# Masks kept as bfloat16 after the first pair of heads, and the first float16 part cast on GpSimd

## The diff under test

In the first pair of heads GpSimd makes the masks as before, and then stores each finished mask (128 x 4096, bfloat16) to a scratch tensor in DRAM. From the last round of the first pair on, the masks are loaded from there, straight into `mask`, in two halves per block, by the SyncE queue; GpSimd makes no more masks, and the adjacency isn't read again. The places of the loads in the queue's list change too. The cast of the first float16 part moves from ScalarE to GpSimd, just ahead of the subtraction that makes the second part, in all pairs.

```diff
--- before.py
+++ after.py
...
         self.adj_in = [sem(f"adj_in{k}") for k in range(PARTS)]
         self.part_made = sem("part_made")
         self.diag_done = sem("diag_done")
-        self.mask_ready = sem("mask_ready")
+        self.mask_ready = [sem(f"mask_ready{b}") for b in range(QB)]
+        self.mask_stored = [sem(f"mask_stored{b}") for b in range(QB)]
         self.masked = sem("masked")
 
 
...
     sp.dma_start(sh.stage[k][:], adj_rows[g, b, :, k * part:(k + 1) * part]).then_inc(sh.adj_in[k], 16)
 
 
+def load_mask(sp, sh, masks, n, g, b, k, first=False):
+
+    half = sh.mask[0].shape[1] // 2
+    S_ROW = 2 * half // BANK
+    if first:
+        sp.wait_ge(sh.mask_stored[b], 16 * masks.shape[0])
+        sp.sem_inc(sh.sp_held, 1)
+    sp.wait_ge(sh.masked, 2 * QB * S_ROW * (n - 1) + ((QB + b) * S_ROW + (k + 1) * (S_ROW // 2)))
+    sp.sem_inc(sh.sp_held, 1)
+    cols = slice(k * half, (k + 1) * half)
+    sp.dma_start(sh.mask[b][:, cols], masks[g, b, :, cols]).then_inc(sh.mask_ready[b], 16)
+
+
 def make_part(nc, pool, sh, n, b, k):
 
     part = sh.stage[0].shape[1]
     S_ROW = PARTS * part // BANK
     pool.wait_ge(sh.adj_in[k], 16 * (QB * n + b + 1))
     if due(n):
+        pool.wait_ge(sh.mask_stored[b], 16 * n)
 
         pool.wait_ge(sh.masked, 2 * QB * S_ROW * (n - 1) + ((QB + b) * S_ROW + (k + 1) * (part // BANK)))
     pool.sem_inc(sh.pool_held, 1)
...
                             ALU.add, ALU.mult).then_inc(sh.part_made, 1)
 
 
-def mend_diagonal(nc, pool, sh, n, g, b):
+def finish_mask(nc, pool, sh, masks, n, g, b):
 
     diag = sh.mask[b][:, bass.ds(g * QB * P + b * P, P)]
     done = DIAG * (QB * n + b)
...
     nc.gpsimd.tensor_scalar(sh.over[:], sh.over[:], 0.0, None, ALU.max).then_inc(sh.diag_done, 1)
     pool.wait_ge(sh.diag_done, done + 2)
     pool.sem_inc(sh.pool_held, 1)
-    nc.gpsimd.tensor_tensor(diag, diag, sh.over[:], ALU.subtract).then_inc(sh.mask_ready, 1)
+    nc.gpsimd.tensor_tensor(diag, diag, sh.over[:], ALU.subtract).then_inc(sh.mask_ready[b], 32)
+    pool.wait_ge(sh.mask_ready[b], 32 * (n + 1))
+    pool.sem_inc(sh.pool_held, 1)
+    pool.dma_start(masks[g, b], sh.mask[b][:]).then_inc(sh.mask_stored[b], 16)
 
 
 def in_turn(tiles, blocks):
...
             for b in range(QB):
                 for k in range(PARTS):
                     make_part(nc, pool, sh, 0, b, k)
-                mend_diagonal(nc, pool, sh, 0, 0, b)
+                finish_mask(nc, pool, sh, scr["mask"], 0, 0, b)
 
         @block.sync
         def _(sp):
...
                     if then is not None:
                         then(n)
 
-            def round_(i, p, g, new_v=False, nxt=None, new_k=False, first=False):
+            def round_(i, p, g, new_v=False, nxt=None, new_k=False, first=False, made=False, first_load=False):
+
 
                 def next_adj(b, k):
-                    if nxt is not None:
+                    if made:
                         load_adj(sp, sh, adj_rows, i + 1, nxt[1], b, k)
 
-                def last_loads(n):
+                def next_mask(b, k):
+                    if nxt is not None and not made:
+                        load_mask(sp, sh, scr["mask"], i + 1, nxt[1], b, k, first=first_load and k == 0)
+
+                def second_row_loads(n):
+                    if n % 2 == 1:
+                        next_mask(0, n // 2)
+                    if n == 3:
+                        next_adj(1, 0)
+
+                def third_row_loads(n):
                     if n > 0:
                         next_adj(1, n)
+                    if n == 2:
+                        next_mask(1, 0)
                     if new_k:
                         load_k(i, nxt[0], (2 * n, 2 * n + 1))
 
...
                     load_q(sp, sh, scr["q"], scr["qx"], nxt[0], nxt[1], 0)
                     if new_k:
                         load_cross(nxt[0], 0)
-                turn_row(i, 1)
-                next_adj(1, 0)
-                turn_row(i, 2, last_loads)
+                turn_row(i, 1, second_row_loads)
+                turn_row(i, 2, third_row_loads)
                 if new_v:
                     reload_v(i, p, 1)
                     sp.wait_ge(y_made, 2 * i)
                     sp.sem_inc(sp_held, 1)
                     load_wo(p)
+                next_mask(1, 1)
 
             load_wo(0)
             for h in range(2):
                 load_v(0, h)
-            round_(0, 0, 0, nxt=(0, 1), first=True)
-            round_(1, 0, 1, nxt=(0, 2))
+            round_(0, 0, 0, nxt=(0, 1), first=True, made=True)
+            round_(1, 0, 1, nxt=(0, 2), made=True)
             with sp.Fori(2, GROUPS - 1) as g:
-                round_(g, 0, g, nxt=(0, g + 1))
-            round_(GROUPS - 1, 0, GROUPS - 1, nxt=(1, 0), new_k=True)
+                round_(g, 0, g, nxt=(0, g + 1), made=True)
+            round_(GROUPS - 1, 0, GROUPS - 1, nxt=(1, 0), new_k=True, first_load=True)
             with sp.Fori(1, PAIRS - 1) as p:
                 round_(p * GROUPS, p, 0, new_v=True, nxt=(p, 1))
                 with sp.Fori(1, GROUPS - 1) as g:
...
             def tiles(t):
                 return t.rearrange("(g b p) o -> g p b o", b=QB, p=P)
 
-            def second_parts(r, u):
-
+            def split_row(r, u):
+
+                h, b = u // QB, u % QB
                 for k in range(2):
+                    cols = slice(k * PIECE, (k + 1) * PIECE)
+                    pool.wait_ge(f_done, 2 * (ROWS * r) + (2 * u + k + 1))
+                    if due(2 * r + h):
+
+                        pool.wait_ge(f_in[b][k], 32 * (2 * r + h))
+                    pool.sem_inc(sh.pool_held, 1)
+                    nc.gpsimd.tensor_scalar(part[0][u % 2][:, cols], row_f[u % 2][:, cols], 1.0, None, ALU.mult)\
+                        .then_inc(first_done, 1)
                     pool.wait_ge(first_done, 2 * (ROWS * r) + (2 * u + k + 1))
-                    cols = slice(k * PIECE, (k + 1) * PIECE)
+                    pool.sem_inc(sh.pool_held, 1)
                     nc.gpsimd.tensor_tensor(part[1][u % 2][:, cols], row_f[u % 2][:, cols], part[0][u % 2][:, cols],
                                             ALU.subtract).then_inc(second_done, 1)
 
...
                 for k in parts:
                     make_part(nc, pool, sh, i + 1, b, k)
 
-            def round_(i, g, before=None, keep=True, norming=False, masks=True, scoring=True, first=False):
+            def round_(i, g, before=None, keep=True, norming=False, masks=False, scoring=True, first=False):
 
                 if not first:
-                    second_parts(i - 1, 3)
+                    split_row(i - 1, 3)
                     if not norming:
                         load_total(i - 1, g, before)
                 if scoring:
-                    second_parts(i, 0)
+                    split_row(i, 0)
                 if norming:
                     normalise(i - 2, g - 1)
                     load_total(i - 1, g, before)
...
                 if masks:
                     make_parts(i, 0, (0,))
                 if scoring:
-                    second_parts(i, 1)
+                    split_row(i, 1)
                 if masks:
                     make_parts(i, 0, (1, 2, 3))
-                    mend_diagonal(nc, pool, sh, i + 1, (i + 1) % GROUPS, 0)
+                    finish_mask(nc, pool, sh, scr["mask"], i + 1, i + 1, 0)
                 if scoring:
-                    second_parts(i, 2)
+                    split_row(i, 2)
                 if masks:
                     make_parts(i, 1, (0, 1, 2, 3))
-                    mend_diagonal(nc, pool, sh, i + 1, (i + 1) % GROUPS, 1)
+                    finish_mask(nc, pool, sh, scr["mask"], i + 1, i + 1, 1)
                 if not first:
                     add_y(i - 1, 1)
                     if keep:
...
 
             y_tiles = scr["y"].rearrange("g b p o -> g p b o")
             nc.gpsimd.memset(eps[:], EPS).then_inc(eps_set, 1)
-            round_(0, None, first=True)
-            round_(1, 0, tiles(x))
-            with pool.Fori(2, GROUPS + 1) as i:
-                round_(i, i - 1, tiles(x))
+            round_(0, None, masks=True, first=True)
+            round_(1, 0, tiles(x), masks=True)
+            with pool.Fori(2, GROUPS - 1) as i:
+                round_(i, i - 1, tiles(x), masks=True)
+            round_(GROUPS - 1, GROUPS - 2, tiles(x))
+            round_(GROUPS, GROUPS - 1, tiles(x))
             with pool.Fori(GROUPS + 1, NORMED + 1) as i:
                 round_(i, (i - 1) % GROUPS, y_tiles)
             round_(NORMED + 1, 0, y_tiles, keep=False)
-            with pool.Fori(NORMED + 2, ROUNDS - 1) as i:
+            with pool.Fori(NORMED + 2, ROUNDS) as i:
                 round_(i, i - (NORMED + 1), y_tiles, keep=False, norming=True)
-            round_(ROUNDS - 1, GROUPS - 2, y_tiles, keep=False, norming=True, masks=False)
-            round_(ROUNDS, GROUPS - 1, y_tiles, keep=False, norming=True, masks=False, scoring=False)
```

(17 more changed lines are left out.)

## The program it belongs to

```python
def _layernorm(x, axis=-1, eps=1e-05): ...

adj = jnp.maximum(adjacency_matrix, jnp.eye(n))          # n = 4096
keys    = jnp.einsum('nj,hjk->hnk', x, Wks)              # 8 heads, key size 64
queries = jnp.einsum('nj,hjk->hnk', x, Wqs)
values  = jnp.einsum('nj,hjk->hnk', x, Wvs)
atts = jnp.einsum('hqk,hmk->hqm', queries, keys) / key_dim ** 0.5
atts = softmax(atts - 1e+16 * (1.0 - adj)[None], axis=-1)
y = jnp.einsum('hqm,hmk,hko->qo', atts, values, Wo)
out = _layernorm(x + y)                                  # 4096 x 256, float32
```

## Where the time went without the edit

| | |
|---|---|
| median of 3 runs | 3388.9 us (3388.25 to 3389.1) |
| the profiled execution | 3395.22 us, its span 3393.7 us |
| mean granted TensorE clock | 0.922 |

### Its profile

One profiled execution on the slowest core, in us unless ns is written; L12 is line 12 of the kernel. 1 busy time (PEld: TensorE's weight loads), 2 busy tenths in 40 slices (PEclk: granted clock), 3 DMA queues, 4 the chain that ended last, 5 costly groups with the idle time before them and its releaser, 6 DMA issues.

```text
span 3393.7 us, 79108 instructions
## 1 busy us (share of the span) xinstructions
PE 2871.9 (85%) x19430; PEld 2186.8 (64%) x19430; DVE 2201.8 (65%) x6108; ACT 2542.3 (75%) x4198; POOL 2083.7 (61%) x1714
## 2 busy tenths in 40 slices
PE   7968988889888988889877988889888788887887
PEld 4426766667666766667666766667666666665666
DVE  4446766667666766667756766667666666666665
ACT  3547877788777877788767877788777777777776
POOL 0016676666766666676666676666756666666665
PEclk7989999999999999999998999999989899889899
DMA  5899988889899988889999988889899777777775
GB/s 162 296 327 193 208 191 195 189 191 210 197 224 230 209 194 193 191 194 202 201 211 234 207 188 196 193 193 210 192 222 234 170 173 173 177 168 165 168 173 106
DMA packets 1265356, 674.38 MB, mean 199 GB/s; under 512 B 1108896, under 2 KB 1175456, under 8 KB 1263520
## 3 DMA queue, kind: packets, MB, share of 16 engines
q1 hardware_dynamic: 1253920, 636.17, 82.5%
q0 software_dynamic: 11392, 37.76, 3.6%
HBM read 338.17 MB, written 62.91 MB: 118 GB/s over the span
## 4 chain that ended last, share of the span: by engine, by line
PE 26%; POOL 18%; SPq 16%; DMA 13%; issue 13%; ACT 3%; DVE 2%; POOLq 1%; DVEq 0%; ACTq 0%
SPq L642 13%; DMA stage<-in_adj_dram 9%; POOL part L723 9%; PE ps_s L822 6%; PE ps_s L827 5%; PE ps_t L843 5%; PE ps_oy L876 4%; POOL mask L97 3%; DMA out_dram<-total 2%; PE ps_oy L852 2%; PE ps_oy L861 2%; SPq L85 2%; POOL total L739 2%; DMA total<-y_scr 2%; ACT row_f L921 1%
## 5 line engine op out<-in xcount | busy, mean ns | idle before, releaser
L822 PE MATMUL ps_s<-k_sb,q_sb 128*128 128x512 f32 x2048 | 1053.2, 514 | 445.9 <-DVE ext L1023 400.5
L723 POOL TENSOR_TENSOR part<-row_f,part 128x1024 f16<-128x1024 f32 x512 | 1083.9, 2139 | 67.5 <-ACT part L936 65.0
L1023 DVE CUSTOM_DVE_ANT_0 row_f<-ps_s,mask 128x512 f32<-128x512 f32 x1024 | 697.5, 686 | 561.8 <-POOL part L723 403.2
L97 POOL TENSOR_SCALAR mask<-stage 128x1024 bf16<-128x1024 f32 x512 | 530.8, 1043 | 747.5 <-DMA stage<-in_adj_dram 511.9
L944 ACT CAST high_w<-ps_t 128x512 fp32r<-128x512 f32 x1024 | 594.7, 581 | 357.2 <-PE ps_t L843 354.9
L1023 DVE CUSTOM_DVE_ANT_0 row_t<-ps_s,mask 128x512 f32<-128x512 f32 x1024 | 694.3, 687 | 245.8 <-PE ps_s L827 234.8
L827 PE MATMUL ps_s<-kx_sb,qx_sb 128*128 128x256 bf16 x4096 | 849.9, 291 | 0.0
L876 PE MATMUL ps_oy<-turned,vf_sb 128*128 128x256 f16 x4096 | 814.7, 283 | 24.8 <-DMA turned<-part 24.8
L1043 DVE TENSOR_TENSOR low_w<-ps_t,high_w 128x512 bf16<-128x512 f32 x1024 | 704.5, 688 | 159.6 <-ACT high_w L944 153.9
L921 ACT ACTIVATE row_f<-row_f,nmax 128x1024 f32<-128x1024 f32 x512 | 589.1, 1151 | 246.2 <-DVE nmax L1035 246.0
L822 PEld LDWEIGHTS ps_s<-k_sb,q_sb 128*128 128x128 f32 x2048 | 413.2, 202 | 527.2 <-DVE ext L1023 458.7
(11 more groups left out here) (77 smaller groups left out, 1728.0 us busy)
## 6 DMA issues: line engine op xcount, KB each, us to landing
stage<-in_adj_dram SPq DMA_DIRECT2D x512, 512.0 KB, 5.3
turned<-part SPq DMA_TRANSPOSE x1024, 3.8
y_scr<-total POOLq DMA_DIRECT2D x48, 256.0 KB, 2.6
total<-y_scr POOLq DMA_DIRECT2D x48, 256.0 KB, 3.4
q_scr<-high SPq DMA_DIRECT2D x32, 256.0 KB, 2.3
q_sb<-q_scr SPq DMA_DIRECT2D x128, 64.0 KB, 4.9
qx_sb<-qx_scr SPq DMA_DIRECT2D x256, 32.0 KB, 4.2
v_scr<-v_hl SPq DMA_DIRECT2D x16, 512.0 KB, 3.6
```

The lines of the kernel that those rows point to most:

```text
L97: nc.gpsimd.tensor_scalar(sh.mask[b][:, k * part:(k + 1) * part], sh.stage[k][:], -1.0, -BIG, ALU.add, ALU.mult).then_inc(sh.part_made, 1)
L723: nc.gpsimd.tensor_tensor(part[1][u % 2][:, cols], row_f[u % 2][:, cols], part[0][u % 2][:, cols], ALU.subtract).then_inc(second_done, 1)
L822: nc.tensor.matmul(ps_s[s % S_RING][:], q_sb[h][:, b * P:(b + 1) * P], k_sb[:, c * S_W:(c + 1) * S_W], start=True, stop=False)
L1023: nc.vector.tensor_tensor_reduce(row[:, at * S_W:(at + 1) * S_W], ps_s[m % S_RING][:], mask[b][:, c * S_W:(c + 1) * S_W], 1.0, 3e38, ALU.a ...
```

## Expected

A chain through GpSimd was taken to hold the kernel once per round, with TensorE and the DMA engines bounding the later pairs' rounds next. 3389 - 240 (later pairs) + 45 (first pair) gave about 3195 us, range 3090 to 3310 us.

## On the chip

Slower: a run takes 10.1% more time than it did.

| | before | after |
|---|---|---|
| median | 3388.57 us (3384.11 to 3389.1, 4 runs) | 3729.85 us (3728.2 to 3730.83, 4 runs) |
| ratio | | 1.101, 95% interval 1.0991 to 1.1029 |
| span of the profiled execution | 3393.7 us | 3729.1 us |
| mean granted TensorE clock | 0.922 | 0.891 |

What follows compares the result with a forecast made beforehand.

Steps and rivals of the forecast that it cites:

- The cost of the cast: All rounds: cast of 1.05 us, 8 per round, moves 8.4 us from ScalarE to GpSimd, leaving GpSimd about 34 us.
- The chain removed from the later pairs: After the first pair: load and mask ahead of row 3's second part go; about 5 of 6.3 us back, 48 rounds, 240 us.
- A reading that made the room look small: Third pair: a round takes 50.6 us on average, TensorE busy 43.6 us at clock 0.93, about 40.5 us at full clock.
- The first pair: Chain kept, one or two casts (1.05 to 2.1 us) and mask stores added: 3 us x 15 rounds, 45 us lost.
- The rival on the slower side: Mask halves land after the round has begun, first pair loses 5 us a round: 3470 us; slower by over 0.2%: 0.10.

## Afterwards

### Why the prediction was wrong

The main cause: the cast, moved to GpSimd, was written as a tensor_scalar with one operation (the instruction does one or two operations with constants on every element), and in that form it takes 2777 ns for 128 x 1024, not about 1050. That is 1421.6 us of GpSimd work over the kernel in place of some 535. GpSimd does its list in order and frees `row_f`, so a full list holds VectorE and TensorE: VectorE's wait for GpSimd's parts grew from 403.2 to 664.3 us. With the cast written with two operations (add 0.0, mult 1.0), and nothing else changed, the kernel took 3191.58 us instead of 3729.85 us: 538 us, more than the whole 341 us that the change lost.

- **The cost of the cast.** The prediction took ScalarE's 1.05 us for the cast over to GpSimd and came to 34 us of GpSimd work a round. This is the step that failed. It measured 2.78 us, 8 times a round, or 13.8 us a round more, and a round of the third pair has GpSimd busy 42.9 us of 47. With the cast written with two operations GpSimd is busy 29.3 us there, under the 34 us. The mask cast's 1043 ns for the same shape seemed to bear the figure out, but it has two operations. The nearer row was the other one-operation tensor_scalar in the trace of the kernel before, the maximum for the diagonal (L110), beside a tensor_tensor of the same size (L107):

```profile
L110 POOL TENSOR_SCALAR over<-over 128x128 bf16<-128x128 bf16 x128 | 67.4, 526 | 25.0 <-POOL over L107 25.0
L107 POOL TENSOR_TENSOR over<-mask,ident 128x128 bf16<-128x128 f32 x120 | 51.7, 430 | 36.6 <-POOL mask L97 36.6
```

With one operation 128 columns took 526 ns, 4.1 ns a column, against 1.02 ns a column for the mask cast. An estimate from rows of that trace alone: tensor_tensor took 430 ns for 128 columns and 2139 ns for 1024, so 1.91 ns a column and a fixed part of some 186 ns; if the one-operation form has the same fixed part, it costs 2.66 ns a column, and a cast of 1024 columns about 2.9 us. The Trainium skill, GPSIMD Engine Reference, section 4.1 (Engine selection), says of GpSimd that one-input work is roughly at line rate. The form with two operations agrees (1045 ns for 1024 columns); the one with a single operation doesn't (2777 ns), and the measurement decides.
- **The chain removed from the later pairs.** It was forecast that loading the masks would give back about 5 of the 6.3 us a round that VectorE stood for GpSimd, in pairs 2 to 4, 240 us. The mechanism was right and its size too small. With the cast left on ScalarE, steady rounds of pairs 2 and 3 fell from about 47 to 39.1 us and those of pair 4 from 53.9 to 43.6 us. In the third pair TensorE's idle time fell from 5.7 to 0.1 us a round, and its busy time from 41.1 to 39.0 us, at a granted clock of 1.00 in place of 0.94. With the cast made as it was, the rounds of pairs 2 and 3 stayed at 47 us: GpSimd's list took the place of the chain. That it did so almost to the microsecond is chance.
- **A reading that made the room look small.** The forecast took 50.6 us for a round of the third pair and 40.5 us for TensorE's work at full clock, from a stretch of 810 us divided by 16. That stretch holds 4978 matmuls, and a round has 296, so it holds 16.8 rounds. A steady round took 46.8 us (twelve of them, 1881.5 to 2442.8 us), TensorE busy 41.1 us of it at 0.94, or 38.6 us at full clock; the rounds of 38.2 and 39.1 us that the runs reached lie there.
- **The first pair.** 3 us a round more were forecast, 45 us in all. The masks' part of it held: with the cast on ScalarE a round took 50.1 us against 46.9. The cast's part did not: a cast of 1045 ns on GpSimd already makes the round 56.5 us, one of 2777 ns 67.3 us. The forecast counted only one or two casts in the chain ahead of the release of `row_f`. In the kernel with the slow cast the list is nearly full, 55 us of 67.5. With the fast cast it is not: GpSimd is busy 41.3 us of 56.5, and the chain of waits there goes through an adjacency load twice in most rounds, once for each block of 128 rows. A load (738.44 us) is followed by its mask, the casts of the next row (751.38 and 754.71), the transposes of that row, which stand in SyncE's queue ahead of the next adjacency loads (755.99 to 770.26), and the next load (771.25). With the cast on ScalarE that chain holds one adjacency load in most rounds. No run took this ring apart; it is read from the traces. This pair lost 287 us, most of the 341.
- **That the sum nearly fits without the slow form** (3195 us forecast, 3191.58 measured with two operations) is two errors that cancel. Against the kernel before, pair 1 of that kernel lost 136 us (654.6 to 791.0 between the same loads), not 45, and pairs 2 to 4 gained 123, 132 and 99 us, 354 and not 240.
- **The rival on the slower side** named late mask loads and put the end at 3470 us. VectorE waited 17.5 us in all for the mask loads, 3 times (`DVE row_f L1053 <- DMA mask<-mask_scr: 17.5, 3, 6.4`, its waits in the kernel after); they were not the cause. Loads that stand behind transposes and so behind GpSimd's casts are in the chain of waits, but they are the adjacency loads of the first pair. The slower side was reached by an instruction price, which the prediction didn't list as a risk.
- **The two halves of the change apart.** The masks alone are a clear gain (3068.4 us, ratio 0.9053). The cast on GpSimd is a loss even in its fast form: 3191.58 against 3068.4 us, as ScalarE has room for it (552 us busy in 600 of the second pair, while TensorE is the busier at 587). In pairs 2 and 3 the fast form is 0.9 us a round ahead (38.2 against 39.1); pair 1 (56.5 against 50.1) and pair 4 (47.6 against 43.6) lose more than that.

Not settled: why ScalarE's cast costs those 0.9 us a round in pairs 2 and 3. TensorE is 98% busy in the second pair in both kernels. Of the matmuls of the third pair only the product with `Wo` is longer with ScalarE's cast (404 against 380 ns, 8 a round), which is 0.2 us; no run separated the rest.

### What to carry to other kernels

Price a moved operation by a row of the new engine in the same form, the number of its operations included, and not only of the same shape; if no such row exists, widen the range. An engine that works in order and frees a ring is a bottleneck as soon as its list fills the round, so add up the whole list, not the pieces that stand in the chain today, and look at what waits behind it in other queues: here transposes waited for the cast, and the loads that GpSimd itself needed waited behind the transposes. Divide a stretch by the rounds that it holds, counted by instructions, before a round is read from it. When a change has two independent halves, look at each: here one gains 9.5% and the other hides it.

### What the hardware showed unexpectedly

On GpSimd a tensor_scalar with immediates over 128 x 1024 float32 took 2774 to 2777 ns with one operation and 1045 to 1049 ns with two, for the order add-mult as for mult-add, and with one operation for bfloat16 output (2776 ns) as for float16. A second operation that does nothing cuts the time by a factor of about 2.65. The cast was run in no other size, and what in the instruction's handling causes this the traces don't show.
